# A perceiver layer: the maximum over partitions behind a branch is taken on GpSimd, where TensorE and VectorE took it

## The diff under test

The maxima `tops` (128 partitions x 2) were turned by two transposes on TensorE into one row of PSUM each, and VectorE reduced them to two numbers on partition 0. Now GpSimd waits for `tops` and does one `partition_all_reduce` with max, which leaves the two maxima on all 128 partitions of `tops_all`. It stands in GpSimd's program between the roots of the first 15 tiles and those of the last one. The product and the comparison on VectorE run on 128 partitions instead of one; the flag is still read from partition 0.

```diff
-                tops_all = psb("tops_all", [1, 2])
+                tops_all = psb("tops_all", [P, 2])
                 reach = psb("reach", [P, XP])
-                twice = psb("twice_bound", [1, 1])
+                twice = psb("twice_bound", [P, 1])
...
-                    step = Chain(pool, s_const, 8 + HG + 2 + 2 - 1)
+                    step = Chain(pool, s_const, 8 + HG + 2 + 2)
...
                     roots(pool, 0)
+                    pool.wait_ge(s_tops, 1)
+                    step(nc.gpsimd.partition_all_reduce(tops_all[:], tops[:], P, bass.bass_isa.ReduceOp.max))
                     step.end()
+                    pool.sem_inc(s_topsall, 1)
                     roots(pool, 1)
...
                         last.then_inc(s_wt, 1)
-                        if n == 3:
-                            pe.wait_ge(s_tops, 1)
-                            for i in range(2):
-                                last = nc.tensor.transpose(bank[1][0:1, i * P:(i + 1) * P], tops[:, i:i + 1], ident[:])
-                            last.then_inc(s_topsall, 1)
                     pe.wait_ge(s_wtc, len(groups))
...
-                    fin = Chain(dve, s_fin, 5)
+                    fin = Chain(dve, s_fin, 4)
...
                     dve.wait_ge(s_topsall, 1)
-                    fin(nc.vector.tensor_reduce(tops_all[:], bank[1][0:1, 0:2 * P].rearrange("p (i n) -> p i n", n=P),
-                                                AX_X, ALU.max))
                     fin(nc.vector.tensor_scalar(twice[:], tops_all[:, 0:1], tops_all[:, 1:2], 2.0 * XD ** -0.5,
                                                  ALU.mult, ALU.mult))
-                    fin(nc.vector.tensor_scalar(needs_all_keys[0:1, :], twice[:], SCORE_ROOM, 0.0, ALU.is_le,
+                    fin(nc.vector.tensor_scalar(needs_all_keys[:], twice[:], SCORE_ROOM, 0.0, ALU.is_le,
                                                  ALU.is_equal))
                     dve.sem_inc(s_known, 1)
```

More of the change, by code:

```diff
@@ L244, in cross_attention @@
                 s_fin = sem("bound_steps")
-                s_tops, s_topsall = sem("tops_ready"), sem("tops_turned")
+                s_tops, s_topsall = sem("tops_ready"), sem("tops_all_ready")
                 ctx_heads = ctx_1024.rearrange("(t f) s d -> f s t d", f=BT)
```

## What the kernel has to compute

```python
x = x + xattn(layernorm(x), ctx, ctx)   # 16 heads of 64, scores * 64**-0.5, causal: query q sees keys 0..q
                                        # (others get -10000 added before the softmax over 257 keys)
x = x + attn(layernorm(x))              # 16 heads of 16, causal over the 32 rows
x = x + ffn(layernorm(x))               # silu(gate) * up, then down; FP4 quantisation in blocks of 16
                                        # of every input and weight
```

## Where the time went without the edit

| | before |
|---|---|
| median of 3 runs | 584.63 us |
| profiled execution | 583.32 us, span 581.4 us |
| TensorE matmul busy | 536.8 us (92%) |
| TensorE weight loads busy | 428.8 us (74%) |
| VectorE busy | 445.5 us (77%) |
| ScalarE busy | 234.0 us (40%) |
| GpSimd busy | 44.9 us (8%) |
| mean granted TensorE clock | 0.976 |

### Its profile

One profiled execution on the slowest core, in us unless ns is written; L12 is line 12 of the kernel. 1 busy time (PEld: TensorE's weight loads), 2 busy tenths in 40 slices (PEclk: granted clock), 3 DMA queues, 4 the chain that ended last, 5 costly groups with the idle time before them and its releaser, 6 DMA issues.

```text
span 581.4 us, 18921 instructions
## 1 busy us (share of the span) xinstructions
PE 536.8 (92%) x7928; PEld 428.8 (74%) x7944; DVE 445.5 (77%) x867; ACT 234.0 (40%) x477; POOL 44.9 (8%) x83
## 2 busy tenths in 40 slices
PE   4979999999999999999985789999999999999865
PEld 3769888889888888888764667777777777777543
DVE  3728789888889888888850569888888888888852
ACT  1323233323233323332343556555555555555211
POOL 5000100000000000000020111111111111111100
PEclk9989999999999999999987989999999999999987
DMA  8991221112211012222200000000000000000000
GB/s 256 347 280 74 72 72 28 45 72 72 72 72 55 18 72 72 72 72 74 75 3 3 3 3 2 9 9 9 9 9 9 9 9 9 9 9 10 10 9 19
DMA packets 13801, 31.03 MB, mean 53 GB/s; under 512 B 976, under 2 KB 10704, under 8 KB 11728
## 3 DMA queue, kind: packets, MB, share of 16 engines
q1 hardware_dynamic: 13776, 30.67, 15.8%
HBM read 28.57 MB, written 2.10 MB: 53 GB/s over the span
## 4 chain that ended last, share of the span: by engine, by line
PE 49%; issue 29%; DVE 13%; ACT 5%; POOL 3%; POOLq 0%; DVEq 0%; ACTq 0%
PE bank L375 10%; PE bank L397 10%; PE bank L422 9%; PE bank L366 9%; PE bank L413 4%; ACT x_oT L504 2%; DVE f_xn L1398 2%; POOL f_rstd L1091 2%; DVE f_h L1407 1%; PE bank L1182 1%; DVE f_amax_x L1493 1%; DVE f_xn L1532 1%; PE bank L1204 1%; ACT a_kblocks L1306 1%; PE bank L1158 1%
## 5 line engine op out<-in xcount | busy, mean ns | idle before, releaser
L375 PEld LDWEIGHTS bank<-x_xcT,xwk 128*128 128x128 f32 x512 | 61.9, 198 | 2.8 <-issue 1.1
L375 PE MATMUL bank<-x_xcT,xwk 128*128 128x128 f32 x512 | 62.3, 282 | 1.4 <-ACT x_xcT L487 1.4
L397 PE MATMUL bank<-xwv,x_xcT 128*128 128x512 f32 x128 | 59.7, 609 | 1.0
L422 PE MATMUL bank<-xwo,x_oT 128*128 128x256 f32 x256 | 59.7, 388 | 0.8 <-ACT x_oT L504 0.8
L366 PE MATMUL bank<-x_xcT,xwq 128*128 128x128 f32 x512 | 59.8, 275 | 0.0
L366 PEld LDWEIGHTS bank<-x_xcT,xwq 128*128 128x128 f32 x512 | 58.5, 192 | 0.0
L422 PEld LDWEIGHTS bank<-xwo,x_oT 128*128 128x128 f32 x256 | 48.6, 195 | 7.7 <-issue 1.4
L518 ACT COPY x_k_blocks<-bank 64x512 f32<-64x512 f32 x32 | 18.6, 581 | 87.8 <-PE bank L375 87.6
L1158 PE MATMUL bank<-wdT,f_hqT 128*128 128x256 f32 x192 | 47.5, 399 | 4.2 <-DVEq L1423 2.3
L1306 ACT ACTIVATE a_kblocks<-bank,head_rows 128x256 f32<-128x256 f32 x128 | 48.4, 499 | 0.0
L1182 PE MATMUL bank<-wgT,f_xqT 128*128 128x192 f32 (+1 forms) x128 | 42.2, 474 | 3.6 <-DVE f_out L1364 3.6
(11 more groups left out here) (152 smaller groups left out, 938.6 us busy)
## 6 DMA issues: line engine op xcount, KB each, us to landing
x_ctx_slab<-in_ctx_dram SPq DMA_DIRECT2D x16, 1028.0 KB, 4.8
out_dram<-f_out SPq DMA_DIRECT2D x16, 128.0 KB, 1.7
xall<-in_x_dram SPq DMA_DIRECT2D x1, 1280.0 KB, 16.2
x_first_keys<-in_ctx_dram SPq DMA_DIRECT2D x4, 320.0 KB, 12.2
xwk<-in_L_xattn_w_k_dram SPq DMA_DIRECT2D x1, 1024.0 KB, 5.1
xwq<-in_L_xattn_w_q_dram SPq DMA_DIRECT2D x1, 1024.0 KB, 7.1
xwv<-in_L_xattn_w_v_dram SPq DMA_DIRECT2D x1, 1024.0 KB, 10.3
xwo<-in_L_xattn_w_o_dram SPq DMA_DIRECT2D x1, 1024.0 KB, 12.8
```

Of the source, the lines that this page charges most:

```text
L375: last = nc.tensor.matmul(bank[2 + j // 4][:, (j % 4) * P:(j % 4 + 1) * P], xwk[:, k, j * P:(j + 1) * P], xcT[:, KD + k, :], start=(k == 0 ...
L397: last = nc.tensor.matmul(bank45[:, half, :], xcT[:, KD + k, :], xwv[:, k, half * 512:(half + 1) * 512], start=(k == 0), stop=(k == KD - 1))
L422: last = nc.tensor.matmul(bank67[:, 0, 0:D], oT[:, j].rearrange("p b q -> p (b q)"), xwo[:, j, :], start=(j == 0), stop=(j == XP - 1))
```

## Measured

Change in run time: +0.54%.

The changed kernel takes 587.55 us (median of 20 runs, 585.27 to 589.22); the kernel before took 584.47 us in the 20 runs it was compared with. The ratio is 1.0054, with a 95% interval of 1.0041 to 1.0066: slower by 3.1 us. The profiled execution took 588.76 us, with a span of 586.8 us and a mean granted TensorE clock of 0.968; it is one of the longer ones of this kernel, while the profiled one before (583.32 us, clock 0.976) is one of the shorter.

What follows compares the result with a forecast made beforehand. The kernel was taken as TensorE-bound nearly throughout, the change acting in TensorE's idle passage between halves. Flag at 299.59 + 9.5 + 0.1 + 0.37 = 309.56 us, 4.9 us late: 584.6 + 4.9 = 589.5 us, range 584.0 to 597.5 us.

Steps and rivals of the forecast that it cites:

- Where the change acts: Between the two halves, TensorE idle: path through weight transposes, ScalarE's copies, flag read and branch; TensorE restarts 4.47 us after last copy.
- The slack: Before the branch: the reduction on GpSimd may take 4.8 us after the maxima are ready before it delays the branch.
- The cost of the reduction: On GpSimd after the first roots: a reduction over all 128 partitions, used once and cold, guessed at 9.5 us.
- The sum: At the branch: flag at 309.56 us, 4.9 us after ScalarE's last copy; TensorE restarts as much later, giving 589.5 us.
- The clock, put at nothing: After the gap between the halves: the clock adds nothing to the time, being at 0.51 there already.
- The other side: On GpSimd: two columns cost no more than the roots' 2.74 us, flag at 302.8 us, time 584.4 us; within 0.3%: 0.25.

## Review

### Why the prediction was right: a late flag, from two thirds of the cost that was guessed

The main cause is one silent stretch of 5.70 us on GpSimd ahead of its first reduction over partitions. It makes the flag, on which the program branches to its second half, 3.3 us later than ScalarE's last weight copy, and every engine waits for the flag. The changed kernel takes 587.55 us, against 584.47 us before. With an ordinary copy in the reduction's place (the maximum over partitions left out), all else alike, it took 583.71 us, ratio to before 0.9992 (0.9975 to 1.0009); with 5.6 us of ordinary GpSimd work ahead of that copy it took 587.47 us.

- **Where the change acts.** The prediction put it at the read of the flag between the two halves, with ScalarE's last weight copy as what the branch waited for. That held: in the chain of the changed kernel ScalarE's copies have given way to GpSimd and the flag, and TensorE restarts 4.57 us after the flag, as it did 4.47 us after the copy.
- **The slack.** It was put at 4.8 us for the reduction, from the trace before. In that trace ScalarE's last copy came late, since the last projection fell into a stretch at a lower clock (0.81) and took 5.41 us instead of 3.72. Counted from the end of the roots the copy came at 5.10 us there and at 3.25 us in the changed kernel. In the four traced kernels with the full clock there it came at 3.25 to 3.3 us, in the one with the copy, where the clock was low there too (0.82), at 4.98 us. The slack was thus read some 1.8 us too large for an execution with the full clock ahead of the branch.
- **The cost of the reduction.** This is the term that was mis-sized. It was a guess of 9.5 us, worked out from no row, for an operation that is used once and cold. From the end of the roots to the end of the reduction it took 306.74 - 300.66 = 6.08 us: 5.70 us of silence and 0.37 us of work. That the cost lies in the first use is shown: a second reduction right behind the first started 0.10 us after it and ran 0.35 us, and that kernel took 589.03 us, not the 593.7 us of two full prices. What fills the silence is not shown by a row.
- **The sum.** The price was 3.4 us too high and the slack 1.8 us too large, and these errors went opposite ways: the flag was expected 4.9 us behind the copy and came 3.3 us behind it. 589.5 us was forecast and 587.55 us measured, slower by 3.1 us where 4.9 were expected. That the number came this close is in part luck. With the true price and the slack as it was read, the same sum would have put the flag at 299.59 + 6.08 + 0.1 + 0.37 = 306.14 us, 1.45 us behind the copy, and the time at 586.1 us.
- **The clock, put at nothing.** The prediction had the clock add nothing, since it was down to 0.51 after the gap already. This step failed for the profiled pair, by 2.5 us. After the restart the clock was 0.56 to 0.59 from 320 to 328 us, where before it was 1.00, and the same work took 22.31 us instead of 19.77. With the copy in the reduction's place it was 329.17 - 309.41 = 19.76 us, with the 5.6 us of work ahead of it 333.46 - 311.06 = 22.40 us: in these the longer idle time of TensorE and a second low stretch go together. They do not always: in the profiled execution with two reductions the stretch took 331.22 - 311.97 = 19.25 us although TensorE had stood idle longest but one (9.24 us), with the clock at 1.00 from 316 to 336 us, and that execution took 586.18 us against a median of 589.03 us. So the loss does not need the second stretch. Grouped by their mean granted clock, the best executions of the changed kernel (0.973 and 0.974) took 585.27 to 586.94 us, and the best before (0.976 and 0.977) 582.22 to 583.32 us, some 3 us apart. How often the second stretch comes, and its share in the median loss of 3.1 us, stays open.
- **The other side.** The strongest way to no change was a reduction as cheap as the roots' 2.74 us, which would leave 584.4 us. The copy, at 0.19 us, gave just that, 583.71 us. The reduction would have met the condition too, by its 0.37 us, without the silence ahead of it.
- **The second silence** of 7.26 us after the reduction was not foreseen. It costs nothing that shows: the kernel with 5.6 us of ordinary work does without it and is as slow, and with the last roots put ahead of the reduction the kernel took 588.89 us, no faster. The program waits for the last roots only from the second tile of the second half on.

### What to carry to other kernels

Price the first reduction over partitions on GpSimd by the gap ahead of its row, not by the row: here 5.7 us before 0.37 us of work, and some 7.2 us again before the next ordinary operation. Where the result of a single one is awaited, as here, two small transposes and a reduction on VectorE were cheaper by 3.1 us. By an estimate from 5.70 + 0.37 us, the reduction on GpSimd is hidden once some 6 us of slack stand behind it; a second one right behind the first adds 0.35 us of work. No run here tried either in a kernel where it would gain. When slack is read from one trace, look at the granted clock of the stretch: another chain that ran at the lower clock makes the slack look larger than it is.

### What the runs showed of the hardware that was not expected

- The silence on GpSimd's way back to ordinary work is longer than the one on its way there: 7.13 and 7.26 us before the first ordinary operation after the reduction, against 5.70, 5.74 and 5.76 us before the reduction itself.
- A reduction with maximum over 128 partitions of two columns in float32 takes 0.35 to 0.37 us on GpSimd once the silence is over, less than one column of powers (0.55 to 0.59 us).
- An idle time of 5.2 us of TensorE before the change brought the lower clock as well (0.51 from 308 to 312 us) as one of 8 to 9 us (0.50). Of the four traced executions with the longer idle time, three had a second low stretch (0.50 to 0.56 from 320 to 324 us) after 0.87 to 0.93 in between, and one had none.
- Executions of one kernel spread by 4 us in this study (585.27 to 589.22 us), which is the size of the effect itself; a single pair of spans here differed by 5.4 us where the medians differ by 3.1.
